# Row maxima in the ring of score tiles, the first item's combination on VectorE, and the latent rows three slots later, in the attention stage of a two-layer kernel

## The chip, the cores and the metric

The kernel runs on one core of a Trainium2 chip. The metric is device time in microseconds (us) of one execution, the median of several. The engines of the core work side by side, each through its own list of instructions in order, and wait for one another by semaphores: PE (TensorE, matrix products; PEld is its weight load), DVE (VectorE), ACT (ScalarE), POOL (GpSimd) and SP (SyncE, which issues DMAs). PSUM, where PE writes, has 8 banks of 128 partitions x 512 float32.

## What is computed

Eight items (sequences) of 512 tokens and 128 features pass through two layers; here the second layer's attention is changed. Cut to what matters:

```
x = x + 0.5 * L0_ffn(layernorm(x))          # prototype experts     \
x = x + L0_attn(layernorm(x))               # sparse attention       } "light" stage
x = x + 0.5 * L0_ffn(layernorm(x))          #                       /
x = x + 0.5 * L1_ffn(layernorm(x))          # mixture of experts, top 2 of 8: moe(0)
x = x + L1_attn(layernorm(x))               # latent attention, 8 heads: the stage of the change
x = x + 0.5 * L1_ffn(layernorm(x))          # moe(1)

def L1_attn(h):
    c_q, c_kv = h @ W_DQ + b_DQ, h @ W_DKV + b_DKV          # 32 latent features each
    q = concat(c_q @ W_UQ + b_UQ, c_q @ W_QR + b_QR)        # per head
    k = concat(c_kv @ W_UK + b_UK, h @ W_KR + b_KR)
    attn = softmax(q @ k.T / sqrt(160))
    return concat_heads(attn @ (c_kv @ W_UV + b_UV)) @ W_O + b_O
```

moe writes its results as rows to `yrow` in HBM; the next stage gathers the two rows of each token and adds them to x with the weights `gk` (the combination).

## The kernel before

The program is written by hand, engine by engine. Its stages follow each other: light (to about 610 us), moe(0) (to 803), attention (to 1372), moe(1). Between moe(0) and attention nothing overlaps: the first item needs results that the last tile of moe(0) scatters.

**Slots.** In attention each engine's list is made by `run_attention` (lines 506 to 514). It walks through slots; a new item enters every 32 slots (`MLA_DELTA`), so that three or four items are in work at a time. In each slot every engine first calls `main(b, u, t)` for the items whose scores are in work, the older item first, and then lets the generator `side(b)` of each item go on to its next `yield`, the older item first. `idle(n)` passes n slots. The number of an item's slot is counted from its entry; its main work runs from slot 32 on, in units u of four slots (t = 0 to 3), with u = -1 at slot 32.

**Main work of an item.** For each of 8 heads: a key product on PE into bank 0 (`kh_psum`, two passes), rounded by ACT one slot later (kR) and finished by DVE two slots later (ks, `ks_ready`). Then four head tiles (scores of 128 queries x 512 keys), whose row maximum DVE takes (nm, `nm_ready`). After four heads the maxima are turned by four small PE transposes into one 4 x 512 tile (`nmT_psum`) and copied by ACT into cqs (`mrow_ready`): `rows_at`, u = 4 and 8, t = 3. With them PE makes the turned score tiles (keys x queries) from u = 5 on, ACT takes their exponential into PT (`p_ready`), and at t = 3 PE multiplies four of them with the latent rows ckt and with ones, the values product (banks 4 and 5). When a half of the heads is done, ACT inverts the sums and DVE makes oT of it (`divide`: off, onum, oT); the next half's first values product waits for `oT_ready`.

**The ring.** Head tiles and turned tiles share banks 1, 2, 3 and 7 in turn (`tile_at` gives the order in which PE makes them, `ring_free` waits for the reader of the tile four places back). Bank 0 is shared in the same way by key products and turned maxima, with a ring of one (`shared_at`, `shared_free`).

**Side work of an item.** POOL combines (from slot 11: eight multiplies, two additions), DVE takes statistics (slot 16), ACT normalises, PE transposes (slot 22), makes the kT product (24), the cq product (27) and the latent rows' product (30); DVE makes cqT of the cq product (29), cqR and cqs (30), and adds the bias to the latent rows (31). PE's latent product waits for `cqT_ready`, since both products use bank 6. Later follow output projection, gate and the scatter for moe(1).

**Before the first item** DVE's `attention_setup` waits for the last two scatters of moe(0), since the arrays that it presets lie where yt was, and presets parts of cqs and kT. SP loads an item's results into gy, with its own wait for the same scatters.

## Time and profile before

| | us |
|---|---|
| median of 3 runs (lowest, highest) | 1604.36 (1594.37, 1607.68) |
| the profiled execution | 1601.51 |
| its span | 1599.9 |
| PE busy (share of the span) | 1245.2 (78%) |
| DVE busy | 935.0 (58%) |
| ACT busy | 714.4 (45%) |
| POOL busy | 456.6 (29%) |

The profile is of one execution. A busy engine is one that executes an instruction; waits and issue aren't counted, and the ends of PE's pipelined products are modelled. The trace gives for each instruction its start and duration, and for idle time the instruction whose semaphore ended it. PEclk is the granted TensorE clock as a share of 2.4 GHz; 0.50 is 1.2 GHz.

### The profile page before, as it was taken

How to read it: one execution, taken by the hardware profiler on the slowest of the kernel's cores; microseconds unless marked ns; L12 is line 12 of the kernel's file. 1: busy time of each engine (PE TensorE's matmuls, PEld its weight loads, DVE VectorE, ACT ScalarE, POOL GpSimd, SP SyncE). 2: the span in 40 equal slices, each digit the busy share in tenths (PEclk: the TensorE clock that was granted, in tenths of full speed). 3: DMA queues.
4: the chain of work that ended last, by engine and by line, in shares of the span. 5: the costliest groups of instructions: out<-in, count | busy, mean ns of one | idle time of the engine just before them, and what ended most of it. 6: DMA issues, size and time to landing. Idle time of an engine off the chain costs nothing.

```text
span 1599.9 us, 20336 instructions
## 1 busy us (share of the span) xinstructions
PE 1245.2 (78%) x6546; PEld 799.8 (50%) x6546; DVE 935.0 (58%) x3086; ACT 714.4 (45%) x1617; POOL 456.6 (29%) x520
## 2 busy tenths in 40 slices
PE   4788888988987764899737888888888886389880
PEld 2556666666665543677513334343333443266660
DVE  2547667667565443666536656657565563366665
ACT  1333434534533313666514535444444444267660
POOL 1133120220220122555652024222242012145552
PEclk9878999998997767999959999999999898599995
DMA  9843930000000005666310000000000000456646
GB/s 330 310 138 139 344 113 1 14 14 1 14 14 1 14 14 180 204 204 224 107 52 21 0 14 27 14 14 14 1 14 14 1 14 14 146 191 204 221 144 177
DMA packets 79369, 147.11 MB, mean 92 GB/s; under 512 B 15616, under 2 KB 41120, under 8 KB 73248
## 3 DMA queue, kind: packets, MB, share of 16 engines
q1 hardware_dynamic: 69280, 125.29, 23.6%
q0 software_dynamic: 9984, 20.53, 3.7%
q8 instruction: 52, 0.85, 0.2%
q14 instruction: 53, 0.43, 0.1%
HBM read 80.44 MB, written 65.34 MB: 91 GB/s over the span
## 4 chain that ended last, share of the span: by engine, by line
PE 58%; DVE 22%; ACT 7%; issue 6%; POOL 4%; DMA 2%; SPq 0%; POOLq 0%; DVEq 0%; ACTq 0%
PE ps L734 53%; PE ps L737 5%; DVE nm L1880 3%; POOL yrow L695 2%; DVE x L1800 1%; ACT light_xn L1145 1%; POOL xrow L664 1%; DVE light_stats L1434 1%; ACT light_arena L1187 1%; DVE ks L1888 1%; DVE light_arena L1470 1%; DVE oT L1824 1%; DVE onum L1822 1%; DVE off L1821 1%; ACT g_xn L1145 1%
## 5 line engine op out<-in xcount | busy, mean ns | idle before, releaser
L1880 DVE TENSOR_REDUCE nm<-ps 128x1 f32<-128x512 f32 x256 | 172.4, 687 | 173.2 <-PE ps L734 172.3
L1367 ACT ACTIVATE PT<-ps 128x512 f32<-128x512 f32 x256 | 148.1, 596 | 218.3 <-PE ps L734 218.1
L695 POOL DMA_INDIRECT yrow<-yt,goal x184 | 184.9, 1005 | 205.3 <-DVE yt L1784 162.0
L1777 DVE TENSOR_TENSOR hl<-hf,hh 128x512 fp32r<-128x512 f32 x184 | 127.5, 693 | 106.7 <-ACT hh L1290 103.6
L1283 ACT ACTIVATE hf<-ps,bcol 128x512 f32<-128x512 f32 x184 | 126.8, 689 | 104.2 <-PE ps L734 68.5
L734 PE MATMUL ps<-xTh,wt 128*128 128x512 f32 x368 | 129.2, 433 | 39.6 <-issue 36.4
L734 PE MATMUL ps<-ks,cqs 102*128 102x512 f32 x256 | 126.3, 499 | 9.3 <-DVE ks L1888 8.4
L734 PE MATMUL ps<-cqs,ks 102*128 102x512 f32 x256 | 118.9, 471 | 6.8 <-ACT cqs L1378 4.1
L734 PE MATMUL ps<-hh,wt 128*128 128x512 f32 x368 | 116.3, 397 | 0.0
L734 PEld LDWEIGHTS ps<-ks,cqs 102*128 102x128 f32 x256 | 51.4, 201 | 96.2 <-issue 66.0
L734 PEld LDWEIGHTS ps<-xTh,wt 128*128 128x128 f32 x368 | 61.1, 195 | 63.3 <-issue 50.4
L734 PEld LDWEIGHTS ps<-pA,light_arena 128*128 128x128 f32 x512 | 73.7, 211 | 36.8 <-issue 28.6
L734 PE MATMUL ps<-PT,ckt 128*32 128x512 f32 x512 | 79.1, 692 | 12.7 <-DVE oT L1824 12.7
L734 PE MATMUL ps<-pB,light_xnT 128*128 128x512 f32 x128 | 82.2, 728 | 6.7 <-ACT light_arena L1187 6.7
L734 PE MATMUL ps<-PT,const 128*32 128x512 f32 x512 | 81.4, 709 | 0.0
L737 PE MATMUL ps<-const,light_arena 128*128 128x128 f32 (+1 forms) x368 | 62.0, 299 | 24.8 <-DVE light_arena L1470 11.8
L734 PE MATMUL ps<-pA,light_arena 128*128 128x128 f32 x512 | 75.8, 296 | 5.1 <-ACT light_arena L1187 4.4
L734 PEld LDWEIGHTS ps<-hh,wt 128*128 128x128 f32 x368 | 69.4, 189 | 16.4
L734 PE MATMUL ps<-xTl,wt 128*128 128x512 f32 x184 | 74.4, 404 | 0.0
L734 PE MATMUL ps<-hl,wt 128*128 128x512 f32 x184 | 73.0, 397 | 0.0
L664 POOL DMA_INDIRECT xrow<-g_xn,pos x32 | 31.5, 985 | 141.2 <-DVE pos L1686 133.9
L1470 DVE TENSOR_TENSOR light_arena<-ps,light_arena 128x512 f32<-128x512 f32 x64 | 44.0, 688 | 44.5 <-PE ps L734 44.0
(325 smaller groups left out, 2523.4 us busy)
## 6 DMA issues: line engine op xcount, KB each, us to landing
wt<-wsplit SPq DMA_DIRECT2D x46, 1024.0 KB
xrow<-empty SPq DMA_DIRECT2D x2, 16770.0 KB, 50.2
xt<-xrow SPq DMA_DIRECT2D x46, 258.0 KB
wsplit<-split SPq DMA_DIRECT2D x16, 512.0 KB, 2.9
stage<-in_w_dram SPq DMA_DIRECT2D x16, 256.0 KB, 3.3
gy<-yrow SPq DMA_DIRECT2D x16, 256.0 KB, 3.3
gz<-yrow SPq DMA_DIRECT2D x16, 256.0 KB, 4.7
yrow<-yt,goal POOLq DMA_INDIRECT x184
```

The source lines that it names most:

```text
L664: nc.gpsimd.indirect_dma_start(out=xrow[r], out_offset=bass.IndirectOffsetOnAxis(ap=pos[:, b, 2 * t + k:2 * t + k + 1], axis=0), in_=rows_ ...
L695: nc.gpsimd.indirect_dma_start(out=yrow, out_offset=bass.IndirectOffsetOnAxis(ap=goal[:, n % TRING, t:t + 1], axis=0), in_=yt[:, n % 2, t, ...
L734: return pe.matmul(o, lhsT, rhs, start=start, stop=stop)
L737: return pe.transpose(o, in_, const[0:in_.shape[0], C_ID:C_ID + in_.shape[0]])
L1145: nc.scalar.activation(lane.xn[:, t, :], x[:, b, t, :], ACT.Identity, bias=lane.off[:, t:t + 1], scale=lane.rstd[:, t:t + 1]).then_inc(nor ...
L1187: nc.scalar.copy(flat(lane.hwT[:, t % 2]), ps[:, lane.A, :]).then_inc(hwT_ready[r], 1)
L1283: nc.scalar.activation(hf[:, k % 2, :], ps[:, 1 + k % 3, :], ACT.Relu, bias=bcol[:, n % TRING, c:c + 1]).then_inc(hf_ready, 1)
L1367: nc.scalar.activation(PT[:, k % 2, t, :], ps[:, RING_BANKS[tile_n[1, n] % RING], :], ACT.Exp).then_inc(p_ready, 1)
L1434: i = nc.vector.bn_stats(lane.stats[:, t, :], src[:, t, :])
L1470: nc.vector.tensor_tensor(lane.hw[:, t % 2].rearrange("p (n j) -> p n j", j=RANK), ps[:, lane.A, :].rearrange("p (n j) -> p n j", j=RANK), ...
L1777: nc.vector.tensor_tensor(hl[:, n % 2, c, :], hf[:, k % 2, :], hh[:, n % 2, c, :].bitcast(F32), ALU.subtract).then_inc(hl_ready, 1)
L1880: nc.vector.tensor_reduce(nm[:, a, h // HQ, t, h % HQ:h % HQ + 1], ps[:, RING_BANKS[tile_n[0, n] % RING], :], X, ALU.max, negate=True).the ...
```

## The change

Three edits, and two that go with them.

1. *The turned maxima go into the ring.* `tile_at` gets them as a third kind; `shared_at` and `shared_free` are gone. Their tile waits for the reader of the tile four places back and holds its bank until ACT has copied it. A key product waits only until ks of the key product before it is made.
2. *The first item's combination goes to DVE*, as eight fused multiply-adds (`combine`, as at the kernel's end), ahead of its statistics. The other seven stay on POOL.
3. *The latent rows' product and its addition move from slots 30 and 31 to slot 33*, behind the item's first key product (slot 32). The counts of `idle` behind them shrink by as much.
4. `attention_setup` waits for `yT_ready` of the last tile and no longer for the last scatters; for that the arrays are laid out in another order, so that yt lies under none of the preset ones.

```diff
 for _s, _items in main_slots():
     for _b, _u, _t in _items:
...
-        if _t == 0 and key_at(_u) is not None:
-            shared_at.append((0, H1 * _b + key_at(_u)))
         if _t == 3 and rows_at(_u) is not None:
-            shared_at.append((1, NQ * _b + rows_at(_u)))
+            tile_at.append((2, NQ * _b + rows_at(_u)))
...
# POOL, side(b)
                 yield from idle(LEAD - 25)
-                pool.wait_ge(gathered[b % 2], 32 * (b // 2 + 1))
-                rows_of = gy[:, b % 2]
...
+                if b > 0:
+                    pool.wait_ge(gathered[b % 2], 32 * (b // 2 + 1))
+                    rows_of = gy[:, b % 2]
...
# PE, side(b)
                 mm(ps[0:3 * DC, SIDE, :], flat(wdq), mlane.xnT).then_inc(cq_psum, 1)
-                yield from idle(3)
+                yield from idle(6)
                 pe.wait_ge(cqT_ready, b + 1)
...
-                yield from idle(6 + POST_AT - LEAD + 7)
+                yield from idle(3 + POST_AT - LEAD + 7)
...
# PE, main(b, u, t)
-                def ring_free(n):
+                def ring_free(tile):
+
+                    n = tile_n[tile]
                     if n >= RING:
                         kind, k = tile_at[n - RING]
-                        pe.wait_ge((nm_ready, p_ready)[kind], k + 1)
+                        pe.wait_ge((nm_ready, p_ready, mrow_ready)[kind], k + 1)
+                    return RING_BANKS[n % RING]
...
-                def shared_free(use):
-                    n = shared_n[use]
-                    if n > 0:
-                        kind, k = shared_at[n - 1]
-                        pe.wait_ge((ks_ready, mrow_ready)[kind], k + 1)
...
                 if t == 0 and key_at(u) is not None:
                     h = key_at(u)
-                    shared_free((0, H1 * b + h))
...
+                    if H1 * b + h > 0:
+                        pe.wait_ge(ks_ready, H1 * b + h)
                     mm(ps[0:KS, 0, :], qk[:, h, :], kT[:, a, :]).then_inc(kh_psum, 1)
                 if t == 3 and rows_at(u) is not None:
                     q = rows_at(u)
                     pe.wait_ge(nm_ready, H1 * T * b + (q + 1) * HQ * T)
-                    shared_free((1, NQ * b + q))
+                    bank = ring_free((2, NQ * b + q))
                     for i in range(T):
-                        m = turn(ps[0:HQ, 0, i * P:(i + 1) * P], nm[:, a, q, i, :])
+                        m = turn(ps[0:HQ, bank, i * P:(i + 1) * P], nm[:, a, q, i, :])
                     m.then_inc(nmT_psum, 1)
...
# ACT, main(b, u, t)
-                    nc.scalar.copy(cqs[KMAX:KCONST, a, 1 + q, :], ps[0:HQ, 0, :]).then_inc(mrow_ready, 1)
+                    nc.scalar.copy(cqs[KMAX:KCONST, a, 1 + q, :], ps[0:HQ, ring_bank(2, NQ * b + q), :]).then_inc(mrow_ready, 1)
...
# DVE
             def attention_setup():
-                for n in (NT - 1, NT - 2):
-                    dve.wait_ge(y_out[n % 2], results_out(n))
+                dve.wait_ge(yT_ready, NT)
...
             def side(b):
                 a, n = b % 2, NB + b
                 yield from idle(LEAD - 20)
+                if b == 0:
+                    dve.wait_ge(gathered[0], 32)
+                    combine(0, gy[:, 0]).then_inc(combined, 3)
                 dve.wait_ge(combined, 3 * b + 3)
...
-                yield
+                yield from idle(3)
                 dve.wait_ge(ckt_psum, b + 1)
...
-                yield from idle(5 + 41)
+                yield from idle(3 + 41)
```

PE's list around the latent rows' product of a steady item, before. `ks,cqs` is a head tile, `cqs,ks` a turned tile, `kT,qk` a key product, `PT,ckt` and `PT,const` the values product, `wkvr,m_xnT` the latent rows:

```order
L734 MATMUL ps<-ks,cqs 128x512 [waits nm_ready]
L734 MATMUL ps<-cqs,ks 128x512 [waits p_ready]
L734 MATMUL ps<-wkvr,m_xnT 128x32 [waits cqT_ready]
L734 MATMUL ps<-wkvr,m_xnT 128x32 x3
L734 MATMUL ps<-ks,cqs 128x512 [waits nm_ready]
L734 MATMUL ps<-cqs,ks 128x512 [waits p_ready]
L734 MATMUL ps<-PT,ckt 32x512 [waits oT_ready,ckt_ready,p_ready]
L734 MATMUL ps<-PT,ckt 32x512 x3
L734 MATMUL ps<-PT,const 32x512 x4
L734 MATMUL ps<-ks,cqs 128x512 [waits nm_ready,ks_ready]
L734 MATMUL ps<-cqs,ks 128x512 [waits p_ready]
L734 MATMUL ps<-kT,qk 102x512 [waits consts_set,kr_ready,ks_ready]
```

The same place in PE's list of the changed kernel, from the values product on:

```order
L740 MATMUL ps<-PT,ckt 32x512 [waits oT_ready,ckt_ready,p_ready]
L740 MATMUL ps<-PT,ckt 32x512 x3
L740 MATMUL ps<-PT,const 32x512 x4
L740 MATMUL ps<-ks,cqs 128x512 [waits nm_ready,ks_ready]
L740 MATMUL ps<-cqs,ks 128x512 [waits p_ready]
L740 MATMUL ps<-kT,qk 102x512 [waits ks_ready,consts_set,kr_ready]
L740 MATMUL ps<-ks,cqs 128x512 [waits nm_ready]
L740 MATMUL ps<-cqs,ks 128x512 [waits p_ready]
L740 MATMUL ps<-wkvr,m_xnT 128x32 [waits cqT_ready]
L740 MATMUL ps<-wkvr,m_xnT 128x32 x3
```

The latent rows now stand behind the values product (with its wait for `oT_ready`), the key product and six score tiles that they stood ahead of.

DVE's list at the same place, before. `nm` is a row maximum, `cqT`, `cqR` and `cqs` are made of the cq product, `ckt<-ps,rows` is the addition to the latent rows:

```order
L1835 TENSOR_SCALAR cqT<-ps,cols 96x512
L1880 TENSOR_REDUCE nm<-ps 128x1
L1888 SCALAR_TENSOR_TENSOR ks<-kR,cols,ps 102x512
L1841 CAST cqR<-cqT 96x512
L1842 SCALAR_TENSOR_TENSOR cqs<-cqR,cols,cqT 96x512
L1880 TENSOR_REDUCE nm<-ps 128x1
L1847 TENSOR_TENSOR ckt<-ps,rows 128x128
L1880 TENSOR_REDUCE nm<-ps 128x1 x3
L1888 SCALAR_TENSOR_TENSOR ks<-kR,cols,ps 102x512
```

The same in the changed kernel:

```order
L1838 TENSOR_SCALAR cqT<-ps,cols 96x512
L1883 TENSOR_REDUCE nm<-ps 128x1
L1891 SCALAR_TENSOR_TENSOR ks<-kR,cols,ps 102x512
L1844 CAST cqR<-cqT 96x512
L1845 SCALAR_TENSOR_TENSOR cqs<-cqR,cols,cqT 96x512
L1883 TENSOR_REDUCE nm<-ps 128x1 x3
L1850 TENSOR_TENSOR ckt<-ps,rows 128x128
L1883 TENSOR_REDUCE nm<-ps 128x1
L1891 SCALAR_TENSOR_TENSOR ks<-kR,cols,ps 102x512
```

The addition moves behind two more maxima and stands one maximum ahead of the item's first ks; the chain from cqT to cqs keeps its order.

PE's list at the second turned maxima (`const,nm`) of a steady item, before:

```order
L734 MATMUL ps<-cqs,ks 128x512 [waits p_ready]
L737 MATMUL ps<-const,nm 4x128 [waits ks_ready,nm_ready]
L737 MATMUL ps<-const,nm 4x128 x3
L734 MATMUL ps<-PT,ckt 32x512 [waits p_ready]
L734 MATMUL ps<-PT,ckt 32x512 x3
L734 MATMUL ps<-PT,const 32x512 x4
L734 MATMUL ps<-ks,cqs 128x512 [waits nm_ready]
```

and in the changed kernel:

```order
L740 MATMUL ps<-cqs,ks 128x512 [waits p_ready]
L743 MATMUL ps<-const,nm 4x128 [waits nm_ready]
L743 MATMUL ps<-const,nm 4x128 x3
L740 MATMUL ps<-PT,ckt 32x512 [waits p_ready]
L740 MATMUL ps<-PT,ckt 32x512 x3
L740 MATMUL ps<-PT,const 32x512 x4
L740 MATMUL ps<-ks,cqs 128x512 [waits p_ready]
```

Nothing moves here; the transposes no longer wait for ks, and the head tile behind the values waits for another reader.

## Rows read from the trace of the kernel before

**Rows 1.** The page, part 4: the chain that ended last, by engine

```profile
PE 58%; DVE 22%; ACT 7%; issue 6%; POOL 4%; DMA 2%; SPq 0%; POOLq 0%; DVEq 0%; ACTq 0%
```

**Rows 2.** Busy time by stretches: stretch, length, busy per engine (instructions), clock

```profile
core 0: us, PE busy (x) PEld busy (x) DVE busy (x) ACT busy (x) POOL busy (x), PEclk, DMA share, GB/s
832.00:1320.00 488.00, 408.02 (x1976) 188.11 (x1976) 304.18 (x761) 223.91 (x466) 123.95 (x155) 0.92 0.04 13
982.40:989.20 6.80, 6.32 (x26) 2.81 (x26) 3.65 (x7) 0.60 (x1) 3.93 (x6) 0.50 0.01 2
999.00:1006.40 7.40, 4.77 (x24) 1.60 (x23) 2.67 (x13) 2.08 (x6) 0.00 (x0) 0.77 0.00 1
```

**Rows 3.** Waits of PE, 832 to 1370 us: us in total, times, longest

```profile
PE ps L734 <- DVE cqT L1835: 18.1, 7, 2.9
PE ps L737 <- DVE ks L1888: 17.7, 8, 2.6
PE ps L734 <- DVE oT L1824: 16.3, 10, 3.5
```

**Rows 4.** Timeline, DVE and POOL around the first combination: start, us, engine, line

```profile
805.11 2.62 DVE L1810 MEMSET cqs<- 6x3072 f32 x1 [10.11 <-DMA yrow<-yt,goal]
...
808.47 4.68 POOL L709 TENSOR_SCALAR gy<-gy,gk 128x128 f32<-128x128 f32 x8 [5.33 <-DMA gy<-yrow]
...
810.34 0.91 DVE L1813 MEMSET cqs<- 4x1024 f32 x1 [0.25 <-issue]
...
813.23 2.60 POOL L713 TENSOR_TENSOR x<-x,gy 128x512 f32<-128x512 f32 x2
815.87 0.87 DVE L1434 BATCH_NORM_STATS2 m_stats<-x 128x6 f32<-128x128 f32 x4 [4.49 <-POOL x L713]
...
830.38 4.66 POOL L709 TENSOR_SCALAR gy<-gy,gk 128x128 f32<-128x128 f32 x8
```

**Rows 5.** Timeline, the first item from the cq product to ks

```profile
824.24 2.02 PE L734 MATMUL ps<-m_xnT,wdq 128*96 128x512 f32 x2 [0.77 <-ACT kT L1328]
...
827.10 1.91 PE L734 MATMUL ps<-wkvr,m_xnT 128*128 128x32 f32 x8 [0.84 <-DVE cqT L1835]
...
828.83 2.01 PE L734 MATMUL ps<-kT,qk 128*102 128x512 f32 x2
829.05 0.29 DVE L1847 TENSOR_TENSOR ckt<-ps,rows 128x128 f32<-128x128 f32 x1 [0.76 <-PE ps L734]
...
831.50 0.75 DVE L1888 SCALAR_TENSOR_TENSOR ks<-kR,cols,ps 102x512 fp32r<-102x512 f32 x1 [2.15 <-ACT kR L1374]
```

**Rows 6.** Timeline of DVE at the kernel's end: 64 fused multiply-adds

```profile
1579.08 17.89 DVE L1800 SCALAR_TENSOR_TENSOR x<-gz,gk,x 128x128 f32<-128x128 f32 x64 [13.30 <-DMA gz<-yrow]
```

**Rows 7.** Timeline at the latent rows of item 3

```profile
979.60 0.39 PE L734 MATMUL ps<-cqs,ks 102*128 102x512 f32 x1
...
981.47 0.69 DVE L1824 TENSOR_TENSOR oT<-onum,inv 128x512 f32<-128x512 f32 x1
...
982.88 1.92 PE L734 MATMUL ps<-wkvr,m_xnT 128*128 128x32 f32 x8 [2.89 <-DVE cqT L1835]
...
984.45 0.75 DVE L1842 SCALAR_TENSOR_TENSOR cqs<-cqR,cols,cqT 96x512 fp32r<-96x512 f32 x1
...
991.16 0.39 PE L734 MATMUL ps<-ks,cqs 102*128 102x512 f32 x1
```

**Rows 8.** Timeline of PE: a values product at full clock and the next tile

```profile
974.29 1.07 PE L734 MATMUL ps<-PT,ckt 128*32 128x512 f32 x8
...
976.14 0.50 PE L734 MATMUL ps<-ks,cqs 102*128 102x512 f32 x1
```

**Rows 9.** Timeline at the second turned maxima of item 2

```profile
998.34 0.69 DVE L1880 TENSOR_REDUCE nm<-ps 128x1 f32<-128x512 f32 x1
...
998.69 0.50 PE L734 MATMUL ps<-cqs,ks 102*128 102x512 f32 x1
...
1001.82 0.60 PE L737 MATMUL ps<-const,nm 128*4 128x128 f32 x4 [2.63 <-DVE ks L1888]
...
1005.51 0.80 PE L734 MATMUL ps<-ks,cqs 102*128 102x512 f32 x1
```

More of the change, by code:

```diff
@@ L140, with ring_bank @@
             tile_at.append((1, H1 * T * _b + (turned_at(_u)[0] * T + turned_at(_u)[1]) * HQ + _t))
-        if _t == 0 and key_at(_u) is not None:
-            shared_at.append((0, H1 * _b + key_at(_u)))
         if _t == 3 and rows_at(_u) is not None:
-            shared_at.append((1, NQ * _b + rows_at(_u)))
+            tile_at.append((2, NQ * _b + rows_at(_u)))
 tile_n = {tile: n for n, tile in enumerate(tile_at)}
-shared_n = {use: n for n, use in enumerate(shared_at)}
+def ring_bank(kind, k):
+    return RING_BANKS[tile_n[kind, k] % RING]
 P1_AT = NSA_AT + NSA_STEPS + FREE[1]
@@ L704, in side @@
                 yield from idle(LEAD - 25)
[L705 to L713 removed]
+                if b > 0:
+                    pool.wait_ge(gathered[b % 2], 32 * (b // 2 + 1))
+                    rows_of = gy[:, b % 2]
+                    for k in range(2):
+                        for t in range(T):
+                            i = nc.gpsimd.tensor_scalar(rows_of[:, k, t, :], rows_of[:, k, t, :], gk[:, b, k, t:t + 1], None,
+                                                        ALU.mult)
+                    i.then_inc(combined, 1)
+                    for k in range(2):
+                        pool.wait_ge(combined, 3 * b + 1 + k)
+                        nc.gpsimd.tensor_tensor(x[:, b], x[:, b], rows_of[:, k], ALU.add).then_inc(combined, 1)
                 yield from idle(25 - 14)
@@ L1366, in main @@
                         act.wait_ge(pv_psum, NQ * T * b + q * T + k - 1)
[L1367 removed]
+                    nc.scalar.activation(PT[:, k % 2, t, :], ps[:, ring_bank(1, n), :],
                                          ACT.Exp).then_inc(p_ready, 1)
```

34 lines of the change are left out of this document (12 added, 22 removed).

## The prediction

> **What bounds the kernel now.** I read the chain of waits on the page first: TensorE (PE) holds 58% of the chain that ended last, VectorE (DVE) 22% [rows 1]. Then the busy time by stretches: in attention's steady part, 832 to 1320 us, PE is busy 408 of 488 us, DVE 304, ScalarE (ACT) 224, GpSimd (POOL) 124, and PE's granted clock is 0.92 of full [rows 2]. So PE is the bound there, what PE waits for is paid in full, and part of the work runs at 1.2 instead of 2.4 GHz. The list of PE's waits names the places [rows 3]: 18.1 us in 7 waits for cqT (longest 2.9), 17.7 us in 8 waits of the row-maxima transposes for ks (longest 2.6), 16.3 us for oT. One item takes about 66 us (the cqT waits of items 2 and 3 end at 917.5 and 983), so the six steady items pay the first 2.89 us and the second 2.63 us each.
>
> The second cost is the clock. In the 6.8 us behind the cqT wait, 982.4 to 989.2, the granted clock is 0.50, that is 1.2 GHz; from 999.0 to 1006.4, around the ks wait, it averages 0.77, that is 3.4 us at 1.2 GHz [rows 2]. The same windows around the other waits show slow stretches of 6.8 us behind five of the six cqT waits (3.4 behind one) and of 3.4 us behind five of the six ks waits: some 54 us of half speed in all.
>
> At the start of attention nothing runs but one chain: results land, POOL combines, DVE takes statistics, and so on to the first score [rows 4, 5].
>
> **The change, part by part.** *First item added on DVE.* POOL took 4.68 us for eight multiplies and 2.60 us for two additions, from 808.47 to 815.83; DVE's statistics began at 815.87 [rows 4]. On DVE it is eight fused operations of the form that the end of the kernel runs 64 times in 17.89 us, 0.28 us each [rows 6]: 2.24 us, done at 810.7. DVE is free by then only because its memsets, 805.1 to 811.3 before, no longer wait for the last scatter; they move to about 795 to 801. Gain 5.1 us; without that move it would be 2.3 (memsets to 811.3, combination to 813.6). The memsets now lie beside POOL's last six scatters. I cost that at nothing: POOL's multiplies beside the memsets took 4.68 us for eight, and 4.66 us with no memset beside them [rows 4]. That is for arithmetic, not for scatters, so the other bound is that POOL stands still for all 5.35 us of memsets.
>
> By the Trainium skill, SBUF — State Buffer, section Who interferes with whom, DVE locks out GpSimd only in two-port modes or with two SBUF inputs, and its box on the "DVE blocks DMA" trap says that such a lock keeps GpSimd from writing descriptors. By the first sentence a memset costs nothing here; were it of the locking kind, the sum would be 5 us worse. No row here shows a memset beside a scatter.
>
> *Latent rows three slots on, first item.* Before: cq product from 824.24 to 826.26, wait for cqT, the latent rows' product to 829.01, key product to 830.84, ks at 831.50 [rows 5]. After: key product at once (2.01 us, to 828.3), latent rows (1.91, to 830.2), the addition on DVE (0.29), which now stands in front of ks: ks at 830.6. Gain 0.9 us, not the 2 us that the key product gains, since DVE's addition holds ks up.
>
> *Latent rows, steady items.* PE's last tile before the wait starts at 979.60, the wait ends at 982.88, and the slot after the one that will hold the latent rows begins at 991.16 [rows 7]: 11.56 us. Now PE goes on with two more tiles (0.23 us apart, to about 980.4) and then reaches the values product, which waits for oT. DVE ends oT at 982.16, directly ahead of cqT [rows 7]. So a wait of 1.8 us takes the place of 2.9. The values take 1.85 us at full clock (974.29 to 976.14) [rows 8], then come two tiles and the key product (0.23, 0.23, 0.46) and the next head tile, which needs the maximum of a tile that stands behind cqT, ks and cqs on DVE. That chain is unchanged: cqs ends at 985.20 [rows 7], a maximum takes 0.69 [rows 9], so PE is let go at about 986.0, some 0.9 us after it is ready. Two tiles and the latent rows (half of 1.92 us, which was at 1.2 GHz) end at 987.5: 3.6 us earlier than before. Nearly all of it is clock: the waits on the path are 1.8+0.9 against 2.9. If the clock is down for 3.4 us behind 982.4, DVE's chain covers a part of it and the gain is 2.9; if it is down for 6.8 us again, values 3.7, tiles and key 1.9, tiles and latent rows 2.8 end at 990.6 and the gain is 0.5. I take 2.7, nearest to one slow stretch: 6 x 2.7 = 16 us.
>
> By the Trainium skill, TensorE: Matmul & The Clock Gate, Part 1, the throttled clock is the default and activity releases it. With that alone, every slow stretch behind a removed wait would go, and this term would be 6 x 3.6 = 22 us. The trace agrees on the direction: both slow stretches follow a wait.
>
> *Row maxima in the ring.* In the second half of each item the transposes waited 2.63 us until DVE had made ks, since both used bank 0 [rows 9]. In the ring they need only the maximum of the head tile four places back. DVE made that at 998.34 to 999.03, and PE ended its tile before at 999.2 [rows 9]: the wait goes. ks itself is there just before 1001.8, where it let PE go; the next head that needs it comes after the transposes (0.6) and the values (1.85), at about 1001.7, so it hardly waits either. From the transposes to the next head it took 3.69 us, partly at 1.2 GHz, against 2.4 at full clock: 1.3 us more. 6 x 2.63 + 5 x 1.3 = 22 us; bounds 15.8 (clock as before) and 22.3. The tile that now holds a ring bank until ACT's copy of it is done delays only the tile four places on; the copy was already awaited one tile sooner by the first turned tile. Cost nothing; were the copy late, it would be 0.6 us in 16 places at most (ACT's small copy).
>
> *Early items.* The lists leave 18.1 - 6 x 2.89 = 0.8 us of cqT and 17.7 - 6 x 2.63 = 1.9 us of ks waits [rows 3] for the first two items: I take 2 of 2.7. The idle-count changes in the side work only keep the later slots in place; the moved arrays of the layout run nothing.
>
> Sum: 5.1 + 0.9 + 16 + 22 + 2 = 46 us. The profiled execution took 1601.5 us (span 1599.9), 2.9 below the median of 1604.36. So 1555.5 in its own terms, about 1558 at the median; I say 1557.
>
> **The rivals.**
> A. *The oT wait takes the cqT wait's place and the clock stays down behind it.* For it: DVE ends oT only 0.7 us before cqT, and 1.8 us is still a long wait. Gain 5.1+0.9+6x0.5+15.8+0 = 25 us: 1577.
> B. *The clock stays up nearly throughout.* Mean clock 0.92 over 488 us means 78 us at 1.2 GHz; 54 lie behind the removed waits, and the other 24 could go too. 46 + 6 x 0.9 + 12 = 63 us, less some overlap: 1541.
> C. *The memsets hold POOL's scatters up*, by up to 5.35 us: 1562. Against: the 4.68 beside 4.66. That hardly moves the forecast.
> D. *The change doesn't do what it says in steady state.* PE meets, at each removed wait, another of the same length (DVE's chain of seven operations from off to cqs is in the same order as before). Only the start counts: 6 us, 1597. Against: the transposes' new wait is for an operation that ended 2.8 us before the old one let PE go.
> E. *Slower.* Place: the stretch from the oT wait to the transposes of each steady item, 980 to 999. Two short waits (1.8 and 0.9) in place of one long one could keep the clock at 1.2 GHz through all of it and on into the next stretch. PE is busy 0.84 of the time and each such us costs half, 0.42 us: the forecast's gain of 46 us, 7.7 per steady item, is gone at 18 us more of half speed per item than I reckon with, and the kernel is over 1% slower from 25 us on: 1618. So the clock would have to be down for a third of each item of 66 us. Today it is down 10.2 us per item at these waits.
>
> **How the numbers follow.** Forecast (1547 to 1572, with C in it) 0.66; A 0.17; B 0.08; D 0.05; E 0.04. The range takes A and B's bounds in: 1540 to 1580. Runs of one kernel here lie within 0.8% (1594.4 to 1607.7), so about 1% is what can be told from no change. Faster by over 1% (below 1588): 0.66+0.17+0.08 = 0.91; within 1%: 0.05; slower 0.04.
>
> **What would show it.** Statistics of the first item 5 us sooner behind the landed results, ahead of them eight fused operations on DVE. No PE wait for cqT; the wait for oT up from 16.3 us by some 11 (6 x 1.8), and some 5 us of short waits for nm. No wait of the transposes for ks. PE's clock over attention above 0.95, the item's period near 60 us instead of 66. Wrong if the stretch behind the oT wait is 6.8 us slow in most items, if POOL's last scatters take over 1 us each beside the memsets, or if another wait of 2 us stands at the transposes.

## The result and the profile after

The changed kernel takes 1540.82 us (median of 4 runs, 1536.34 to 1545.14) where the kernel before took 1606.02 in the same set (1594.37 to 1615.79): a ratio of 0.960, 95% interval 0.953 to 0.967. The forecast was 1557, with a range of 1540 to 1580; the gain is about 65 us where 46 were reckoned. In the sets of the runs below the kernel before had medians of 1596.65 to 1601.53, and against those the gain is 56 to 61. The profiled execution took 1545.14 us, its span is 1543.5, that is 56.4 less than before. Two executions of the runs below were disturbed, one of the kernel before (1881.45 us) and the profiled one of the kernel with the first item back on POOL (1562.31 us), and the ratios leave them out.

Where the 56.4 us lie can be read from four instructions of each trace: POOL's last scatter of moe(0), the first item's statistics, its first ks, and PE's last product of the last gate (`g_es`). Before, they start at 802.17, 815.87, 831.50 and 1367.87; after, as in these rows of the timeline (start, us, engine, line):

```profile
796.89 0.97 POOL L698 DMA_INDIRECT yrow<-yt,goal  x1 [0.30 <-issue]
803.05 2.32 DVE L1801 SCALAR_TENSOR_TENSOR x<-gy,gk,x 128x128 f32<-128x128 f32 x8 [6.36 <-DMA gy<-yrow]
805.40 0.87 DVE L1435 BATCH_NORM_STATS2 m_stats<-x 128x6 f32<-128x128 f32 x4
...
815.60 1.91 PE L740 MATMUL ps<-kT,qk 128*102 128x512 f32 x2
...
817.30 1.75 PE L740 MATMUL ps<-wkvr,m_xnT 128*128 128x32 f32 x8
...
819.10 0.29 DVE L1850 TENSOR_TENSOR ckt<-ps,rows 128x128 f32<-128x128 f32 x1 [1.27 <-PE ps L740]
819.30 0.74 DVE L1891 SCALAR_TENSOR_TENSOR ks<-kR,cols,ps 102x512 fp32r<-102x512 f32 x1
...
1310.66 0.59 PE L740 MATMUL ps<-g_es,const 128*128 128x2 f32 x2 [1.84 <-ACT g_ek L1348]
```

| us | before | after | less by |
|---|---|---|---|
| start to the last scatter (not touched by the change) | 802.2 | 796.9 | 5.3 |
| last scatter to the first statistics | 13.7 | 8.5 | 5.2 |
| statistics to the first ks | 15.6 | 13.9 | 1.7 |
| first ks to the last gate product: "attention" below | 536.4 | 491.4 | 45.0 |
| from there to the end | 232.0 | 232.9 | -0.9 |

I don't count the first row as the change's: up to the last scatter both programs run the same order of work but for the presets beside the last six scatters, and the 6 us are there before those. The first scatter of moe(0) starts at 637.9 us before and 631.9 after, and the last six take 6.4 us in both. Over all 14 profiles, whatever the edit, the last scatter began between 783.8 and 803.7 us. So below I compare not the whole but the three rows in the middle, 565.7 against 513.8 us, called **the stage**.

The same stretches by busy time, before and after (length, busy per engine, clock, as in [rows 2]):

```profile
831.50:1367.90 536.40, 437.81 (x2149) 202.97 (x2149) 322.17 (x857) 242.72 (x511) 134.24 (x171) 0.91 0.04 13
```

```profile
819.30:1310.70 491.40, 422.56 (x2149) 198.70 (x2149) 322.77 (x858) 242.23 (x511) 135.83 (x173) 0.93 0.04 14
819.00:1263.00 444.00, 392.81 (x1976) 183.92 (x1976) 305.50 (x762) 223.47 (x467) 126.33 (x158) 0.95 0.05 14
```

PE runs the same 2149 instructions. It is idle for 536.4 - 437.8 = 98.6 us before and 491.4 - 422.6 = 68.8 after: **29.8 us of the gain are waits**. The same instructions take 437.81 - 422.56 = **15.3 us less, and that is clock**: by the trace's record of it, 99.5 us of the stretch before were at 1.2 GHz and 64.7 after, and half of that difference, 17.4, is what it would give if PE were never idle in it. The list of PE's waits over the stretch says which waits (it answers to [rows 3]):

```profile
PE ps L740 <- DVE oT L1824: 24.1, 16, 3.5
PE ps L743 <- DVE g_pm L1657: 10.1, 8, 1.5
PE ps L740 <- DVE g_dg L1675: 9.8, 7, 2.2
PE ps L740 <- DVE ks L1891: 7.3, 5, 2.5
```

The waits for cqT (18.1 us) and of the transposes for ks (17.7) are gone; the one for oT has grown by 7.8, to 24.1. The chain of waits on the page, against [rows 1], gives PE a larger share still: the stage was bound by PE and is so more than before.

```profile
PE 61%; DVE 20%; ACT 7%; issue 6%; POOL 3%; DMA 2%; SPq 0%; POOLq 0%; DVEq 0%; ACTq 0%
```

The two places of a steady item. First PE's timeline at item 4's latent rows (of item 3 in [rows 7]), with DVE's oT and the operation behind it:

```profile
1018.24 0.39 PE L740 MATMUL ps<-cqs,ks 102*128 102x512 f32 x1
1018.72 0.49 PE L740 MATMUL ps<-ks,cqs 102*128 102x512 f32 x1
1019.16 0.49 PE L740 MATMUL ps<-cqs,ks 102*128 102x512 f32 x1
1020.94 1.94 PE L740 MATMUL ps<-PT,ckt 128*32 128x512 f32 x8 [1.29 <-DVE oT L1824]
1022.62 1.91 PE L740 MATMUL ps<-PT,const 128*32 128x512 f32 x8
...
1026.36 0.98 PE L740 MATMUL ps<-wkvr,m_xnT 128*128 128x32 f32 x8
1027.17 0.48 PE L740 MATMUL ps<-ks,cqs 102*128 102x512 f32 x1
```

```profile
1020.10 0.69 DVE L1824 TENSOR_TENSOR oT<-onum,inv 128x512 f32<-128x512 f32 x1
...
1023.75 0.68 DVE L1883 TENSOR_REDUCE nm<-ps 128x1 f32<-128x512 f32 x1
```

and the clock behind the wait, by stretches:

```profile
1021.00:1024.40 3.40, 3.40 (x16) 0.59 (x16) 3.37 (x6) 0.00 (x0) 0.49 (x1) 0.51 0.00 0
1024.40:1040.00 15.60, 15.60 (x91) 8.48 (x87) 10.17 (x28) 7.70 (x16) 8.73 (x12) 1.00 0.12 34
```

From the last tile ahead of the old place to the head tile in slot 33 behind the new one it took 11.56 us (979.60 to 991.16) and now takes 8.93 (1018.24 to 1027.17): 2.63 less. Behind the wait for oT the clock is at 1.2 GHz for 3.4 us, then full to 1040. Second, the transposes of the turned maxima ([rows 9]); there is no wait left in front of them:

```profile
1034.43 0.49 PE L740 MATMUL ps<-cqs,ks 102*128 102x512 f32 x1
1034.92 0.60 PE L743 MATMUL ps<-const,nm 128*4 128x128 f32 x4
1035.45 1.06 PE L740 MATMUL ps<-PT,ckt 128*32 128x512 f32 x8
...
1037.30 0.50 PE L740 MATMUL ps<-ks,cqs 102*128 102x512 f32 x1
```

From the transposes to the next head it is 2.38 us, where it was 3.69. The cq products of items 2 and 7 (`wdq`) give the period of an item: (1192.53 - 898.61) / 5 = 58.78 us, against 66.25 before (911.30 to 1242.54).

### The profile page after: what moved, and what is told of

It reads as the page before. It is cut to its first block, busy times and chain, and to the rows that moved or that the text cites. A ratio compares the mean times of both kernels' runs of the same rounds, so it can differ in the third digit from the quotient of the medians.

```text
span 1543.5 us, 20333 instructions
## 1 busy us (share of the span) xinstructions
PE 1228.0 (80%) x6546; PEld 794.9 (52%) x6546; DVE 936.9 (61%) x3094; ACT 713.3 (46%) x1617; POOL 448.7 (29%) x510
## 4 chain that ended last, share of the span: by engine, by line
PE 61%; DVE 20%; ACT 7%; issue 6%; POOL 3%; DMA 2%; SPq 0%; POOLq 0%; DVEq 0%; ACTq 0%
PE ps L740 55%; PE ps L743 6%; DVE nm L1883 2%; POOL yrow L698 2%; DVE x L1801 1%; ACT light_xn L1146 1%; POOL xrow L667 1%; ACT light_arena L1188 1%; DVE light_stats L1435 1%; ACT g_xn L1146 1%; DVE light_arena L1471 1%; DVE oT L1824 1%; DVE onum L1822 1%; DVE off L1821 1%; DVE light_arena L1500 1%
## 5 line engine op out<-in xcount | busy, mean ns | idle before, releaser
L740 PEld LDWEIGHTS ps<-ks,cqs 102*128 102x128 f32 x256 | 51.2, 200 | 90.0 <-issue 54.7
L740 PEld LDWEIGHTS ps<-xTh,wt 128*128 128x128 f32 x368 | 61.3, 196 | 64.0 <-issue 51.2
L740 PE MATMUL ps<-PT,ckt 128*32 128x512 f32 x512 | 72.4, 637 | 20.5 <-DVE oT L1824 20.5
L740 PE MATMUL ps<-PT,const 128*32 128x512 f32 x512 | 75.4, 658 | 0.0
L740 PEld LDWEIGHTS ps<-cqs,ks 102*128 102x128 f32 x256 | 49.2, 195 | 41.0 <-ACT PT L1368 20.5
```

The costliest lines, as they stand in the source:

```text
L740: return pe.matmul(o, lhsT, rhs, start=start, stop=stop)
```

## The experiments

The ring and the latent rows' move were each tried alone, each of the three parts was taken out, one run undoes only the presets' move, and six fill or shift waits. Lengths are of one profile each, and the same kernel was not profiled twice. What can be told from nothing is seen in three pairs that run the same code from the second item on: without the ring and with the latent move alone, without the latent move and with the ring alone, after and with late presets. Their periods differ by 0.5, 0.2 and 0.3 us and their attention by up to 2.6. Idle and busy are PE's in attention; "slow" is the time per item at 1.2 GHz in the trace's record of the clock, over the same five items as the period. The ratio is to the kernel before, on the same chip.

| kernel | ratio (95%) | scatter to stats, to ks | attention | idle | busy | period | slow |
|---|---|---|---|---|---|---|---|
| before | 1 | 13.7, 15.6 | 536.4 | 98.6 | 437.8 | 66.25 | 11.6 |
| after | 0.960 (0.953, 0.967) | 8.5, 13.9 | 491.4 | 68.8 | 422.6 | 58.78 | 4.1 |
| after without the ring | 0.984 (0.976, 0.992) | 8.4, 13.3 | 527.1 | 89.0 | 438.1 | 64.66 | 11.6 |
| after without latent move | 0.980 (0.974, 0.986) | 8.4, 15.6 | 509.2 | 79.9 | 429.3 | 61.31 | 6.8 |
| after, first item on POOL | 0.965 (0.959, 0.971) | 13.6, 13.4 | not used | | | | |
| after, presets late | 0.969 (0.964, 0.974) | 11.5, 12.9 | 494.0 | 70.0 | 424.0 | 58.45 | 3.4 |
| before with the ring | 0.982 (0.975, 0.989) | 13.4, 15.6 | 511.5 | 78.0 | 433.5 | 61.47 | 6.8 |
| before with latent move | 0.990 (0.983, 0.996) | 13.5, 13.9 | 527.9 | 87.9 | 440.0 | 64.14 | 10.2 |
| before, 5 products filled in | 0.993 (0.990, 0.997) | 13.6, 15.6 | 532.2 | 78.7 | 453.5 | 64.86 | 6.8 |
| before, 3 products filled in | 0.993 (0.990, 0.995) | 13.6, 15.6 | 526.5 | 82.4 | 444.1 | 64.71 | 8.2 |
| after, latent one slot on | 0.971 (0.965, 0.977) | 8.4, 15.6 | 498.6 | 69.0 | 429.6 | 59.98 | 6.8 |
| after, 1 product filled in | 0.963 (0.958, 0.967) | 8.5, 13.9 | 494.3 | 62.2 | 432.1 | 58.90 | 4.1 |
| after, cqT a slot sooner | 0.960 (0.955, 0.964) | 8.5, 13.9 | 488.0 | 65.3 | 422.7 | 57.85 | 3.4 |
| the same, gate a slot later | 0.960 (0.955, 0.965) | 8.4, 13.9 | 487.6 | 65.0 | 422.6 | 57.87 | 3.4 |

The period holds steady items only. Attention holds two stretches more, from the first ks to item 2's cq product and from item 7's to the last gate, in which few items are in work. They behave otherwise (us, PE's; "slow" is the time at 1.2 GHz):

| kernel | five steady items: length | idle | busy | slow | ahead of them: length, slow | behind them: length, slow |
|---|---|---|---|---|---|---|
| before | 331.2 | 54.5 | 276.7 | 58.0 | 79.8, 10.9 | 125.3, 30.5 |
| after | 293.9 | 32.8 | 261.2 | 20.5 | 79.3, 20.7 | 118.1, 23.5 |
| after, presets late | 292.3 | 32.7 | 259.5 | 17.1 | 74.8, 6.8 | 126.9, 44.8 |
| after without the ring | 323.3 | 46.3 | 277.0 | 58.0 | 76.2, 3.4 | 127.6, 36.6 |
| after without latent move | 306.5 | 40.7 | 265.9 | 34.1 | 77.8, 11.4 | 124.9, 37.1 |
| before with the ring | 307.4 | 40.6 | 266.7 | 34.1 | 79.3, 23.9 | 124.9, 37.1 |
| before with latent move | 320.7 | 46.8 | 273.9 | 51.2 | 79.6, 16.8 | 127.6, 36.6 |
| before, 3 products filled in | 323.5 | 41.2 | 282.3 | 41.0 | 77.9, 8.0 | 125.1, 30.4 |

The kernel after and the one with late presets run the same code behind the steady items, and yet 8.8 us lie between them there, with 23.5 against 44.8 us at 1.2 GHz. So what a part is worth is read from the steady items.

**Taking the ring out** of the changed kernel (bank 0 shared again):

```diff
-                    bank = ring_free((2, NQ * b + q))
+                    shared_free((1, NQ * b + q))
```

> The changed kernel with the turned maxima back in bank 0, shared with the key products (DVE's first combination and the later latent rows stay). Theory 1 (each removed wait is paid in full, and the slow clock behind it with it): the transposes wait for ks again, 2.6 us in each of six steady items, each with 3.4 us at 1.2 GHz behind it: 22 us slower than the changed kernel, about 1563. Rival (what the ks wait costs is taken over by another wait that stood behind it): within 5 us of the changed kernel, 1541 to 1546. Rival (the clock alone does it, and stays up once the cqT waits are gone): 16 us, 1557, with no slow stretch behind the ks waits.

The stage is 548.8 us, so the ring on top of the rest is worth 35.0 us, where 22 were reckoned and none of the three theories had more. Per steady item it is 5.88 us.

**Taking the latent rows' move out** (idle counts back, product at slot 30, addition at 31):

```diff
-                yield from idle(6)
+                yield from idle(3)
                 pe.wait_ge(cqT_ready, b + 1)
```

> The changed kernel with the latent rows' product back in slot 30 and their addition in 31. Theory 1: PE waits 2.9 us for cqT in each of six steady items, with 3.4 to 6.8 us at 1.2 GHz behind it; the term was 2.7 us an item, 3.6 if no slow stretch is left in the changed kernel, and the profile of the changed kernel has slow stretches of 3.4 us at one place an item only: 22 us slower, about 1563. Rival (the oT wait behind it and DVE's chain make the move worth little): 3 us, 1544.

The stage is 533.2 us: 19.4 longer, 17.8 of it in attention (11.1 idle, 6.7 busy), near the theory's 22 and far from the rival's 3. Per steady item it is 2.53 us, 1.58 of it idle.

**The first item's combination back on POOL**, with the old arrangement of the arrays and the presets' old wait:

```diff
-                    combine(0, gy[:, 0]).then_inc(combined, 3)
...
-                dve.wait_ge(yT_ready, NT)
+                for n in (NT - 1, NT - 2):
+                    dve.wait_ge(y_out[n % 2], results_out(n))
```

> The changed kernel with the first item's combination back on POOL, and DVE's presets behind the last scatters again (with the arrays in their old order). Theory 1: statistics of the first item 5 us later behind the last scatter (13.7 instead of 8.5 us), and nothing else: 1546. Rival (DVE's presets beside POOL's scatters hold these up in the changed kernel, so undoing it gives something back): under 3 us.

Statistics start 13.6 us behind the last scatter and not 8.5, as the theory has it. In the time of the whole the 5 us don't show: 0.965 against 0.960, with intervals of 0.006 to 0.007 either way. **Only the presets' wait back**:

```diff
-                dve.wait_ge(yT_ready, NT)
+                for n in (NT - 1, NT - 2):
+                    dve.wait_ge(y_out[n % 2], results_out(n))
```

> The changed kernel with only the wait of DVE's presets put back: they wait for the last scatters of moe(0) as before, the first combination stays on DVE. Theory 1: presets end 6 us behind the last scatter's landing, as in the kernel before (811.3 against 805.1), 2.8 us later than DVE could begin the combination: 2.8 us slower than the changed kernel, 1544. Rival (presets beside scatters cost POOL as much as they save DVE): same as the changed kernel.

```profile
802.68 0.91 DVE L1814 MEMSET cqs<- 4x1024 f32 x1 [0.25 <-issue]
803.64 0.34 DVE L1801 SCALAR_TENSOR_TENSOR x<-gy,gk,x 128x128 f32<-128x128 f32 x1
...
805.98 0.87 DVE L1435 BATCH_NORM_STATS2 m_stats<-x 128x6 f32<-128x128 f32 x4
```

In this timeline of DVE the combination stands behind the last memset, and the statistics come 11.5 us behind the scatter: the presets' move is worth 3.0 of the 5.2 us, against 2.8 in the forecast. The other 2.2 are DVE's speed. The median of the whole is 8 us above that of the kernel after, more than the start explains. The profiles don't tell why: behind the steady items this kernel is 8.8 us longer, ahead of them 4.5 shorter (second table).

**The ring alone**, in the kernel before:

```diff
-            shared_at.append((1, NQ * _b + rows_at(_u)))
+            tile_at.append((2, NQ * _b + rows_at(_u)))
```

> The kernel before with the turned maxima in the ring alone. Measured from the last scatter of moe(0) to the last product of the last item's gate, the kernel before takes 566 us, the changed one 514, it without the ring 549 and without the later latent rows 533. Theory 1 (each part pays for its own waits and the clock behind them): no wait of the transposes for ks, the cqT waits of 2.9 us stay with 3.4 to 6.8 us of slow clock behind each: 22 us off, 544. Rival (the clock ties the parts together: fewer waits leave the clock up at places that no part touches, such as behind the gate's waits): 27 us or more off, 539 or less, with fewer slow stretches behind the gate's waits than in the kernel before.

and **the latent rows' move alone**:

```diff
-                yield from idle(3)
+                yield from idle(6)
                 pe.wait_ge(cqT_ready, b + 1)
```

> The kernel before with the latent rows three slots on alone. Theory 1: oT waits of 1.3 us in place of the cqT waits, the ks waits of 2.6 us stay: 16 us off the 566 us of the stage, and 1 to 2 us at the first item, 549. Rival (the parts are tied by the clock, and this one is worth less while the ks waits stay): 10 to 12 us off, 555, with three slow stretches of 3.4 us an item as in the changed kernel without the ring.

The ring alone shortens attention by 24.9 us: 20.6 idle, 4.3 busy. The latent move alone shortens it by 8.5: 10.7 less idle, but 2.2 more busy. That "more" is from the two ends, where its slow time is 12 us above that of the kernel before; in the five steady items the ring alone takes off 23.9 us (13.9 idle, 10.0 busy) and the latent move 10.5 (7.7 idle, 2.8 busy). The stages are 540.5 and 555.3 us: the first lies between its theory (544) and its rival (539), the second is the rival's. With the ring alone, the slow stretch stands behind the cqT wait (the first row), and the 3.4 us at or just behind the gate, which the kernel before had in four of its items, are gone though the waits of the gate are still there (second row, by stretches of this kernel):

```profile
1030.00:1037.00 7.00, 6.32 (x26) 2.81 (x26) 3.85 (x7) 0.60 (x1) 3.92 (x6) 0.53 0.00 0
1061.00:1070.00 9.00, 6.58 (x37) 3.23 (x35) 7.99 (x35) 2.43 (x5) 0.00 (x0) 1.00 0.00 1
```

The same around the gate in the kernel before, where the same three waits of 1.2 to 1.5 us stand:

```profile
1082.00:1090.00 8.00, 6.10 (x25) 1.99 (x25) 5.56 (x24) 2.12 (x4) 0.00 (x0) 0.79 0.00 1
```

So the ring alone is worth more than its own place gives (2.63 + 1.31 = 3.94 us by the rows above and [rows 9], for 4.78 of the period). With the latent move alone most items have three slow stretches of 3.4 us, behind oT, behind ks and at the gate, as its rival said: 10.2 us for the 11.6 before.

**Filling the cqT wait**, first with five products of no use, in the kernel before (they write a part of the bank that nobody reads):

```diff
+                for _ in range(5 if b >= 2 else 0):
+                    mm(ps[3 * DC:P, SIDE, :], ones[:, 0:DC], mlane.xnT)
                 pe.wait_ge(cqT_ready, b + 1)
```

> The kernel before with five products of no use (ones with the normalised rows, 512 columns, into the unused partitions 96 to 127 of bank 6) set ahead of each wait for cqT from item 2 on. They need about 0.46 us each, 2.3 us, so the wait for cqT still ends at the same operation and nothing else changes. Theory 1 (of what the cqT wait costs, more than half is slow clock behind it): the slow stretches of 6.8 us behind it shrink or go, the path from the last tile before the latent rows to the second slot behind them is 2 to 3.5 us shorter: 12 to 20 us off the stage's 566 us. Rival (the wait itself is the cost, the clock falls for some other reason): the stage stays at 566 us, with the same slow stretches.

This run was badly sized: the five took 4.48 us, not the wait's 2.89. The clock behind the projection stayed full, but the next wait got a slow stretch of 6.8 us in place of 3.4 (timeline, then stretches):

```profile
983.41 4.48 PE L734 MATMUL ps<-m_xnT,const 128*32 128x512 f32 x10
...
1003.77 0.58 PE L737 MATMUL ps<-const,nm 128*4 128x128 f32 x2 [2.63 <-DVE ks L1890]
```

```profile
984.00:994.00 10.00, 9.91 (x45) 3.94 (x43) 7.07 (x13) 2.82 (x6) 5.25 (x8) 1.00 0.00 0
1003.00:1011.00 8.00, 7.23 (x27) 2.63 (x27) 2.40 (x7) 1.95 (x5) 0.00 (x0) 0.58 0.00 0
```

So I ran it again with **three**:

```diff
+                for _ in range(3 if b >= 2 else 0):
```

> The kernel before, with three products of no use (about 0.9 us each by the run with five, so 2.7 us together) in front of the projection's product that waits 2.89 us for cqT, from the second item on. Nothing of the computation is left out. Theory (what the wait costs beyond its own length is the slow clock behind it): the wait is filled nearly to its end, the order of the rest stays, the clock behind the projection stays up and the stretch of 6.8 us goes; if no other stretch takes its place, an item falls from 66.3 to about 63.4 us and the stage from the last scatter to the last gate's sum from 566 to about 552 us, the whole by about 14 us. Rival (the slow stretch only moves behind the next wait, as with five products): the period stays near 66 and the stage near 566 us.

```profile
1040.56 2.76 PE L734 MATMUL ps<-m_xnT,const 128*32 128x512 f32 x6
1043.51 1.08 PE L734 MATMUL ps<-wkvr,m_xnT 128*128 128x32 f32 x8 [0.19 <-DVE cqT L1837]
```

```profile
1043.00:1050.00 7.00, 6.72 (x37) 3.32 (x36) 5.50 (x10) 2.19 (x5) 4.10 (x6) 1.00 0.00 0
1017.00:1024.00 7.00, 7.00 (x28) 2.96 (x28) 4.51 (x22) 4.56 (x14) 2.39 (x3) 0.51 0.05 18
```

Now nothing is changed but that PE is busy where it idled: the place is as long as before, only the clock differs. Behind the projection it is full; in item 3 a stretch of 6.8 us stands behind the gate's wait for g_dg instead, where the kernel before had 3.4 at most. Attention is 9.9 us shorter, 7.7 of it in the steady items, between the two theories (14 and 0), and the whole is clear of noise (0.993, 0.990 to 0.995): filling 16 us of waits returned 10 us of clock. So waits do cost clock, but the slow stretch is not tied to the wait that was filled.

**Filling the oT wait** of the kernel after with one product:

```diff
+                    if q == 0 and k == 0 and 0 < b < NB - 1:
+                        mm(ps[3 * DC:P, SIDE, :], ones[:, 0:DC], mlane.xnT)
```

> The kernel after, with one product of no use (about 0.9 us) right ahead of the first values product, which waits 1.28 us for oT, in the items from the second on. Nothing of the computation is left out. Theory (the wait itself, although only 1.3 us long, is what the slow stretch of 3.4 us follows): the stretch goes, an item falls by 0.9 to 1.5 us, from 58.8 to about 57.5, and the stage from 514 to about 506 us. Rival (the clock falls by the work of a longer stretch, or the slow stretch moves behind the gate's waits of 1.2 to 1.5 us): period within 0.5 us of 58.8, stage 512 to 518 us.

```profile
1008.03 1.06 PE L740 MATMUL ps<-PT,ckt 128*32 128x512 f32 x8 [0.21 <-DVE oT L1827]
...
1041.41 0.38 PE L740 MATMUL ps<-g_dg,const 2*128 2x2 f32 x2 [1.25 <-DVE g_dg L1678]
```

```profile
1007.00:1014.00 7.00, 6.65 (x36) 2.99 (x34) 6.56 (x12) 2.64 (x6) 2.91 (x4) 1.00 0.00 0
1042.00:1049.00 7.00, 7.00 (x28) 3.05 (x28) 4.63 (x22) 4.41 (x14) 2.11 (x3) 0.51 0.03 9
```

The theory fell here. The wait is 0.21 us, the clock behind it full, and the period is 58.90 us where it was 58.78, with the same 4.1 us of slow clock per item: it now stands at the gate, around the waits for g_pm and for the second half's oT, or behind g_dg.

**One slot in place of three** for the latent rows, in the kernel after:

```diff
-                yield from idle(6)
+                yield from idle(4)
                 pe.wait_ge(cqT_ready, b + 1)
```

> The changed kernel with the latent rows moved by one slot in place of three (product in slot 31, behind the values product, addition in slot 32). Theory 1 (what counts is that the product stands behind the values product with its wait for oT): no wait for cqT in steady items, the stage as long as in the changed kernel but for the first item, where the latent rows stand ahead of the key product again: 1 to 2 us slower, 515 to 516 us. Rival (it has to be behind the key product and DVE's later operations): a wait of 1 us or more comes back in each item, 520 us or more.

One slot already removes the cqT wait, and the oT wait is 1.29 us as with three. Attention is 7.2 us longer all the same (6.0 of it in the steady items), with the same idle time (69.0 against 68.8): in items 4 to 6 two more slow stretches per item stand at the gate. At the start the first ks comes 1.7 us later. The stage is 522.6 us: the number is the rival's (520 or more), but the wait that the rival puts there has not come back, so neither of the two has the mechanism.

Two tries for a faster kernel. **cqT on DVE one slot sooner**, and from the second item on the latent rows back at slot 30 (the expectation says one slot; it is three sooner than in the kernel after):

```diff
-                yield from idle(6)
+                yield from idle(6 if b == 0 else 3)
                 pe.wait_ge(cqT_ready, b + 1)
...
-                yield from idle(11)
+                yield from idle(10)
```

> The kernel after, with DVE's copy cqT one slot sooner and the latent rows' product back by one slot, for the items from the second on, so that the latent product stands in the wait for oT. Nothing of the computation is left out. Theory: the 1.28 us wait shrinks by the product's length and its slow stretch with it, 0.9 to 1.5 us per item, stage from 514 to about 508 us, the whole about 5 us under the kernel after. Rival (cqT is then late for the projection's product in the new place, and the wait stands there): no gain, stage 512 to 520 us.

```profile
1019.34 0.97 PE L740 MATMUL ps<-wkvr,m_xnT 128*128 128x32 f32 x8
...
1021.82 1.07 PE L740 MATMUL ps<-PT,ckt 128*32 128x512 f32 x8 [0.95 <-DVE oT L1824]
```

The latent rows stand ahead of the wait now, and oT is not late: the values product starts 5.6 us behind the item's cq product, as in the kernel after (1016.22 to 1021.82 here, 1015.35 to 1020.94 there). But of the 0.81 us that the latent product takes, only 0.33 come off the wait for oT; the rest fills pauses of the two tiles behind it, which each waited for a reader (0.48 and 0.44 us apart in the timeline of the kernel after, 0.32 here). What is gained is its old place behind the values: the period is 0.93 us shorter, as the theory reckoned though not by the wait, and attention 3.4. In the median of the whole it can't be told from the kernel after. **The gate one slot later** besides:

```diff
-                yield from idle(2)
+                yield from idle(3)
```

> As the run before it, and with PE's transpose of the gate's maxima and the ranks' products one slot later, where the kernel after waits 1.49 and 1.25 us per item for DVE. Nothing of the computation is left out. Theory (those two waits are exposed and each feeds the slow clock): they shrink by 1 us each at least, an item falls to about 56.5 us, and the stage to 495 to 502 us, the whole to 1525 to 1530 us. Rival (what follows on DVE needs the ranks at once, so that the delay comes back as a wait behind the gate): stage within 4 us of 508.

```profile
1040.18 0.27 PE L743 MATMUL ps<-const,g_pm 128*2 128x128 f32 x1 [1.02 <-DVE g_pm L1657]
...
1042.33 1.06 PE L740 MATMUL ps<-PT,ckt 128*32 128x512 f32 x4 [1.65 <-DVE oT L1824]
```

By the lists of waits of the two kernels, g_pm falls from 10.2 to 7.1 us and g_dg from 9.6 to 7.0, while oT grows from 22.0 to 25.1, ks from 6.3 to 7.9 and PT from 4.2 to 4.8: idle 65.0 for 65.3 us. The stage is 509.9 us; the rival holds.

## Why the prediction came out as it did

The direction and the places were right; the range was kept by 0.8 us, since 1540.82 lies at its lower end. Of the signs named, the waits for cqT and of the transposes for ks are gone and the period is 58.8 us for 60; but the wait for oT grew by 7.8 us and not 11, no 5 us of waits for nm came, and the clock over attention is 0.93, not above 0.95 (it is 0.97 over the five steady items). By its steps:

- **First item on DVE: right.** 5.2 us for 5.1; eight operations in 2.32 us for 2.24. Statistics at +8.5 and no longer +13.7.
- **Memsets beside scatters cost nothing: right**, and rival C is out. In POOL's timeline the scatters beside the memset of 2.62 us take 0.96 and 0.97 us and start 1.27 apart, as the last two before did (0.97, 800.90 and 802.17). The last six scatters take 6.4 us from first start to last in all 14 profiles, beside presets or not:

```profile
790.42 2.62 DVE L1810 MEMSET cqs<- 6x3072 f32 x1 [0.69 <-issue]
```

```profile
790.53 0.96 POOL L698 DMA_INDIRECT yrow<-yt,goal  x1 [0.30 <-issue]
...
793.07 0.97 POOL L698 DMA_INDIRECT yrow<-yt,goal  x1 [0.30 <-issue]
```

 The rule of the Trainium skill, SBUF — State Buffer, section Who interferes with whom, by which a memset should not lock GpSimd out, agrees with these rows.
- **Latent rows, first item:** 1.7 us for 0.9. PE's key product starts at 815.60, not behind the cq product's modelled end of 815.80, and the latent rows took 1.75 us for 1.91; the mechanism (ckt ahead of ks on DVE) is as forecast.
- **Latent rows, steady items: the size right, the make-up wrong.** 2.63 us at the place and 2.1 to 2.5 per period (alone, and on top of the ring), for the 2.7 reckoned. But the forecast built it as almost no change in waits (1.8 + 0.9 for 2.9) and all clock. Measured are 1.5 to 1.6 us of waits per item and 0.6 to 0.9 of clock. The wait for oT is 1.29 us and not 1.8, because PE's two tiles start 0.44 to 0.48 us apart there and not the 0.23 that I took: in the timelines each starts right behind the end of its tile's reader, DVE's maximum at 1018.66 and ACT's exponential at 1019.11. And the 0.9 us wait for a maximum doesn't exist in this item, because the values product runs at 1.2 GHz (1020.94 to 1024.4) and gives DVE that time: its maximum is there at 1024.43, before PE's head tile at 1025.49. In item 5, where the clock stays up, it does exist: the maximum ends at 1084.43, and the head tile starts 1.11 us behind the key product (1083.37) and not 0.46.

```profile
1084.48 0.50 PE L740 MATMUL ps<-ks,cqs 102*128 102x512 f32 x1
```

```profile
1083.75 1.96 DVE L1883 TENSOR_REDUCE nm<-ps 128x1 f32<-128x512 f32 x3
```

 The forecast had both cases, the clock down or DVE in the way, and took a value between them.
- **Ring: the term that was mis-sized.** 22 us forecast; 24.9 alone, 35.7 in attention on top of the rest. Its waits are as reckoned: the ks wait gone (17.7 us of [rows 3]), nothing late in its place, and the first turned tile waits for ACT's copy no longer than before (3.6 us in 9 waits, 4.1 before). Its clock part was read from the 3.4 us around the wait itself, 6.5 us in all, 1.1 per item. In the steady items it was 2.0 per item alone and 3.2 on top of the rest: the slow stretches at the gate went too.
- **Early items: 0.5 us for 2.** From the first ks to item 2's cq product it takes 79.3 us for 79.8. PE is idle 3.7 us less there, but 20.7 us are at 1.2 GHz where 10.9 were, a term that the forecast put at nothing.
- **The sum.** In attention 40 us were forecast, about 19 of waits and 21 of clock; measured are 29.8 and 15.3. Per steady item the forecast is 2.8 us of waits and 3.6 of clock; measured are 4.3 and 3.1. So the waits' part was too low and the clock's somewhat too high, and that the total came near is partly luck. The other 5.3 us of the profile's gain lie ahead of the stage and are not the change's.
- **The parts add in waits and nearly in clock.** In the five steady items the idle time of the two parts alone is 13.9 + 7.7 = 21.6 us for 21.7 together, the busy time 10.0 + 2.8 = 12.8 for 15.5. In attention as a whole 24.9 + 8.5 = 33.4 stand against 45.0, but 9 of the 11.6 us between them lie behind the steady items, where the same code differs by 8.8 us in two kernels; that more of the clock comes back when both waits are gone is thus not shown, since the 2.7 us of the steady items are what two kernels of the same code can differ by over five items (0.5 each). The times of the whole don't tell it either: 0.982, 0.990 and the first item's 5 us make 0.969, against 0.960 with 0.953 to 0.967.
- **Each slow stretch as belonging to the wait ahead of it: wrong.** The forecast priced the clock so. Filling one wait moved the stretch to another, and the ring alone took away stretches at the gate, whose waits stayed.
- **Rivals.** A is out: the stretch behind oT is 3.4 us in five of the six steady items and none in the sixth, never 6.8. (A's own sum gives 1579 and not 1577, which changes nothing.) B's 1541 is the number measured, but that is luck: the clock over 819 to 1263 us is 0.95, not nearly full, the waits did part of what B gave to the clock, and 5.3 us lie ahead of the stage. D and E are out. On the clock: the rule of the Trainium skill, TensorE: Matmul & The Clock Gate, Part 1, that activity releases the clock, agrees with the kernel of three filled products, whose attention is 9.9 us shorter with nothing else changed. By itself it doesn't tell why one filled product in the kernel after brought nothing.

Over the runs: take from each period the item's waits at the places named above, any useless product, and half of its slow time. Before: 66.25 - 9.44 - 5.8 = 51.0; after: 58.78 - 5.21 - 2.05 = 51.5; ring alone 61.47 - 6.79 - 3.4 = 51.3; three products: 64.71 - 6.76 - 2.76 - 4.1 = 51.1; one product: 58.90 - 4.12 - 0.92 - 2.05 = 51.8. So an item is some 51 us of full-clock work in all of them (the five lie within 0.8 us), and what the edits changed was its waits and how long the clock was down.

**Open:** which wait the clock answers to. Between two kernels with equal idle time (latent rows one slot on, and three) the slow time per item is 6.8 against 4.1 us (3.4 with late presets, the same code). None of these runs tells what decides that, nor what sets the clock at the two ends of attention.

## What to carry to other kernels

Price a wait on the bounding engine by its own length, which adds up over several edits (21.6 us for 21.7 here). Price the clock for the whole period of the loop, with a wide bound, because a slow stretch can move to a wait that the edit doesn't touch, or go from one. Read both from the steady items: at the ends of the loop the same code differed by 4.5 and 8.8 us here. When a wait is to be put in another's place, count the tiles between with the spacing that the trace shows at that very place, and don't add a wait that only exists at full clock to a stretch that only exists at the slow one. Before moving an operation on PE later, see what stands behind it: the gate one slot later took 5.7 us off its own waits and gave 5.3 back in those for oT, ks and PT.

## What was not expected of the hardware

- A wait of under 1.3 us, with PE busy around it, can be followed by 3.4 us at 1.2 GHz, and the same wait in another item of the same execution by none. In the kernel after, the oT wait of item 4 (1.29 us, above) is followed by a clock of 0.51; that of item 5 (1.28 us, ended at 1080.94) is not:

```profile
1080.00:1086.00 6.00, 4.97 (x31) 2.57 (x32) 5.64 (x10) 1.92 (x5) 2.10 (x3) 1.00 0.00 0
```

- Time in which PE idled and time in which it ran useless products cost the same at their place, yet the second returned 0.6 us of clock per us filled in one kernel (9.9 us for 16) and none in another (one product in the oT wait), which no view of the kernel before told.
